# GpSimd multiplies the attention probabilities by the inverted row sums, outside thirteen supersteps of each image's clustering

**Profiler page.** One profiled execution on the slowest core, in us unless ns is written; L12 is line 12 of the kernel. 1 busy time (PEld: TensorE's weight loads), 2 busy tenths in 40 slices (PEclk: granted clock), 3 DMA queues, 4 the chain that ended last, 5 costly groups with the idle time before them and its releaser, 6 DMA issues.

```text
span 1011.9 us, 28548 instructions; the slowest of 8 cores (1008.1 to 1011.9 us)
## 1 busy us (share of the span) xinstructions
PE 914.3 (90%) x10800; PEld 612.8 (61%) x10800; DVE 680.1 (67%) x2238; ACT 634.9 (63%) x2055; POOL 235.7 (23%) x169
## 2 busy tenths in 40 slices
PE   2787889999989999999999999999999999999887
PEld 1566646676665655676666655676666656666554
DVE  5574577755778687665787677756778666666662
ACT  3130368656567769666576769765577766777773
POOL 4393000267510000266610000265620000000000
PEclk8697899999999999999999999999999999999997
DMA  7112031211212222211213132201113131212310
GB/s 175 32 36 75 9 67 39 53 46 36 53 53 61 59 68 66 53 37 46 52 35 73 43 89 66 54 15 39 46 29 57 29 76 47 60 53 54 65 28 28
DMA packets 58863, 53.16 MB, mean 53 GB/s; under 512 B 10196, under 2 KB 55960, under 8 KB 58728
## 3 DMA queue, kind: packets, MB, share of 16 engines
q1 hardware_dynamic: 57380, 50.64, 21.0%
q10 hardware_dynamic: 1348, 0.71, 0.4%
HBM read 31.11 MB, written 20.28 MB: 51 GB/s over the span
## 4 chain that ended last, share of the span: by engine, by line
PE 69%; ACT 13%; DVE 8%; issue 6%; POOL 3%; DMA 1%; ACTq 0%; DVEq 0%; POOLq 0%
PE bank L1210 13%; PE bank L1037 9%; PE bank L1199 9%; PE bank L1051 8%; PE bank L1094 8%; PE bank L1176 7%; PE bank L1045 6%; ACT prob L591 4%; ACT probT L600 4%; PE bank L1152 3%; POOL nrm L543 3%; ACT sq L626 3%; DVE prob L996 1%; DVE msc L758 1%; PE bank L1121 1%
## 5 line engine op out<-in xcount | busy, mean ns | idle before, releaser
L600 ACT ACTIVATE probT<-bank 112x512 f32<-112x512 f32 (+1 forms) x296 | 173.6, 587 | 177.6 <-PE bank L1210 177.6
L591 ACT ACTIVATE prob<-msc,nmx 128x196 f32<-128x196 f32 x588 | 264.4, 452 | 24.3 <-DVE nmx L758 15.4
L758 DVE CUSTOM_DVE_ANT_0 msc<-bank,bmask 128x196 f32<-128x196 f32 x588 | 177.0, 356 | 92.9 <-PE bank L1199 91.2
L1210 PE MATMUL bank<-id_s,prob 128*112 128x128 f32 x1176 | 186.4, 281 | 26.3 <-ACT probT L600 23.6
L543 POOL TENSOR_TENSOR nrm<-nrm,nhalf 112x16 f32<-112x16 f32 x56 | 164.8, 2960 | 51.2 <-DVE nrm L935 51.2
L1210 PEld LDWEIGHTS bank<-id_s,prob 128*112 128x112 f32 x1176 | 125.3, 134 | 83.8 <-issue 62.2
L996 DVE TENSOR_TENSOR prob<-prob,rden 128x784 f32<-128x784 f32 x148 | 144.3, 975 | 5.1
L1037 PE MATMUL bank<-xband,qk_s 96*128 96x448 f32 x336 | 140.5, 542 | 0.0
L1199 PE MATMUL bank<-kpad,qwin 32*64 32x196 f32 x2352 | 132.8, 336 | 0.8 <-DVE kpad L824 0.8
L1094 PE MATMUL bank<-wq,xtok 97*112 97x288 f32 x448 | 125.5, 419 | 6.3 <-DVE xT L878 3.7
L1176 PE MATMUL bank<-probT,vring 112*32 112x64 f32 (+1 forms) x4704 | 108.5, 225 | 20.0 <-ACT probT L600 19.6
(11 more groups left out here) (132 smaller groups left out, 991.5 us busy)
## 6 DMA issues: line engine op xcount, KB each, us to landing
vring<-value_map SPq DMA_DIRECT2D x256, 73.5 KB
value_map<-vst SPq DMA_DIRECT2D x56, 168.0 KB
out<-xbuf SPq DMA_DIRECT2D x56, 168.0 KB, 2.1
xbuf<-in_x SPq DMA_DIRECT2D x12, 672.0 KB, 6.1
xbuf<-in_x SPq DMA_DIRECT2D x4, 336.0 KB, 7.7
mask_scratch<-in_table SPq DMA_DIRECT2D x48, 1.5 KB
wq<-in_w1t ACTq DMA_DIRECT2D x2, 192.0 KB
mask_scratch<-bmask SPq DMA_DIRECT2D x1, 294.0 KB
```

The source lines that it names most:

```text
L591: last = nc.scalar.activation(prob[:, n % PROBS, j, 0:NK], msc[:, n % SCORED, j, :], ACT.Exp, bias=nmx[:, n % SCORED, j:j + 1], scale=-1.0 ...
L600: nc.scalar.activation(probT[:, d % 2, 0:m], psT[0:KA, 0:m], ACT.Copy).then_inc(s_trs.sem, 1)
L758: last = nc.vector.tensor_tensor_reduce(out=msc[:, n % SCORED, j, :], in0=psS[j][:, NK * (n % 2):NK * (n % 2) + NK], in1=bmask[:, pair, :] ...
L1210: last = mm_t(psT[0:KA, 256 * j + 128 * k:256 * j + 128 * k + 128], prob[:, (STEPS * img + d) % PROBS, j, KA * k:KA * k + KA], id_s[:, :])
```

**Starting point.**

- time, median of 3 runs: 1012.72 us (1012.67 to 1013.16)
- the profiled execution, its own time: 1013.74 us
- its span on the slowest core: 1011.9 us (all cores 1008.1 to 1011.9)
- TensorE matmuls busy: 914.3 us, 90%
- VectorE busy: 680.1 us, 67%
- ScalarE busy: 634.9 us, 63%
- GpSimd busy: 235.7 us, 23%
- chain that ended last, by engine: PE 69%, ACT 13%, DVE 8%, issue 6%, POOL 3%, DMA 1%
- busy tenths in 40 slices, PE: 2787889999989999999999999999999999999887
- the same, DVE: 5574577755778687665787677756778666666662
- the same, POOL: 4393000267510000266610000265620000000000

**Task.**

```python
# layer 0: clustering (8 heads of 32, 2x2 folds, 2x2 centres per fold)
xn = _gn(x)                                     # group norm
xq, val = conv1x1(xn, W1, b1), conv1x1(xn, Wv, bv)
cn, xn = unit(pooled centres), unit(pixels)     # divided by their norms
sim = sigmoid(beta + alpha * einsum('bmc,bnc->bmn', cn, xn))
mask = one_hot(argmax(sim, axis=1))             # the nearest centre of each pixel
agg = (einsum('bmn,bnc->bmc', sim * mask, vf) + center_values) / (mask.sum(-1) + 1)
x = x + conv1x1(einsum('bmn,bmc->bnc', sim * mask, agg), W2, b2)
# layer 1: attention of each pixel to its 7x7 surroundings (6 heads of 32)
q, k, v = qkv of _gn(x)
attn = softmax(q . k of the 49 neighbours + bias_table, axis=2)
x = x + conv1x1(sum of attn * v, proj_w, proj_b)
```

**Modification.** Three things are changed. The multiplication of superstep k's probabilities by the inverted row sums is done by GpSimd for 109 of the 148 supersteps; VectorE keeps it in supersteps 11 to 23 of images 0 to 2 (39 supersteps), where GpSimd has the next image's chunks. VectorE still inverts the row sums in all, into a buffer that is now doubled. GpSimd's program is rewritten as a list by superstep, with its older work placed at the supersteps where it falls due. And the argmax stages "minima", "firsts" and "masks" on VectorE stand behind the first bank it empties in their superstep instead of behind all of them.

```diff
+def divider(g):
+    return "dve" if g < SS * (B - 1) and CHUNKS <= g % SS < MINIMA[1] else "pool"
...
-        rden = sb("rden", [128, 4])
+        rden = sb("rden", [128, 2, 4])
...
+        def probabilities(k):
+            p = 2 * k % PROBS
+            return prob[:, p:p + 2, :, 0:NK].rearrange("p a b n -> p (a b) n")
...
-            for img in range(B):
-                inverse_std(img, 0)
+            def centres_and_chunks(img):
...
+            def rest_of_chunks(img):
                 for c in range(2, TT):
                     if img:
                         chunk(img, c)
                     inverse_norms(img, c - 2)
                 inverse_norms(img, TT - 2)
                 inverse_norms(img, TT - 1)
-                inverse_std(img, 1)
+
+            for g in range(-SS, END):
+                lay = cluster(g)
+                if lay and lay[1] == MEAN1:
+                    inverse_std(lay[0], 1)
+                if duos(g - 1) and divider(g) == "pool":
+                    k = g - 1
+                    pool.wait_ge(s_rden.sem, k + 1)
+                    four = probabilities(k)
+                    nc.gpsimd.tensor_tensor(four, four, rden[:, k % 2, :, None].broadcast_to([128, 4, NK]), ALU.mult)\
+                        .then_inc(s_norm.sem, 1)
+                if lay and lay[1] == MEAN0:
+                    inverse_std(lay[0], 0)
+                if lay and lay[1] == CENTRE:
+                    centres_and_chunks(lay[0])
+                if lay and lay[1] == CHUNKS:
+                    rest_of_chunks(lay[0])
...
+            def amid_jobs(img, k):
+                for part in range(2):
+                    if k == MINIMA[part]:
+                        argmax(img, part, "minima")
+                    if k == FIRSTS_OF[part]:
+                        argmax(img, part, "firsts")
+                    if k == MASKS[part]:
+                        argmax(img, part, "masks")
...
                     dve.wait_ge(s_exp.sem, s_exp.at(img, d + 1))
-                    if k:
+                    if k >= 2:
+                        dve.wait_ge(s_norm.sem, k - 1)
+                    nc.vector.reciprocal(rden[:, k % 2, :], den[:, k % 2, :]).then_inc(s_rden.sem, 1)
+                    if divider(g) == "dve":
                         dve.wait_ge(s_norm.sem, k)
-                    nc.vector.reciprocal(rden[:, :], den[:, k % 2, :]).then_inc(s_rden.sem, 1)
-                    dve.wait_ge(s_rden.sem, k + 1)
-                    p = 2 * k % PROBS
-                    four = prob[:, p:p + 2, :, 0:NK].rearrange("p a b n -> p (a b) n")
-                    nc.vector.tensor_tensor(four, four, rden[:, :, None].broadcast_to([128, 4, NK]), ALU.mult).then_inc(s_norm.sem, 1)
+                        dve.wait_ge(s_rden.sem, k + 1)
+                        four = probabilities(k)
+                        nc.vector.tensor_tensor(four, four, rden[:, k % 2, :, None].broadcast_to([128, 4, NK]), ALU.mult)\
+                            .then_inc(s_norm.sem, 1)
                 lay = cluster(g)
                 if lay:
                     before_jobs(*lay)
-                for job in JOBS[g]:
-                    if emptier(job) == "dve" and job not in urgent:
-                        empty(job)
+                own = [job for job in JOBS[g] if emptier(job) == "dve" and job not in urgent]
+                for job in own[0:1]:
+                    empty(job)
+                if lay:
+                    amid_jobs(*lay)
+                for job in own[1:]:
+                    empty(job)
                 if lay:
                     after_jobs(*lay)
```

More of the change, by code:

```diff
@@ L956, in after_jobs @@
                         argmax(img, part, "cosines")
[L957 to L962, removed]
                 if k == MEAN1 - 1:
```

**Effect.** Run time stayed within half a per cent, up by 0.41%.

The changed kernel takes 1017.06 us (median of 6 runs, the lowest 1015.52) against 1012.87 us before: ratio 1.0041, 95% interval 1.0029 to 1.0053. It is slower by 4.2 us. Executions in which the cores of a die ran at a lower clock throughout are left out of all comparisons; of the changed kernel's six that was one (1133.27 us). The profiled execution took 1015.52 us, its cores 1009.7 to 1013.4 us.

A forecast was written before the change was run, and what follows sets the result against it. The prediction took TensorE to bound the kernel from the first attention superstep on. Relief of 7.5 us against about 5 us of added latency gave 1012.7 - 7.5 + 5 = 1010.2 us, range 1004 to 1017.

The forecast's parts named there:

- What bounds the kernel: From the first attention superstep on, TensorE bounds the kernel; VectorE matters only where TensorE or ScalarE waits for it.
- Relief of VectorE: About 8 of ScalarE's 15.4 us waits for maxima back, some 6 reaching TensorE, plus 1 to 2 us from banks emptied sooner.
- The longer product is hidden in a typical superstep: In a typical superstep of the last image, product ready at 972.82, turned at 975.30: 1.1 us more latency is hidden.
- Price of the tight turns: Where TensorE already waited for the product, 13 times, about three should cost the added 1.1 us each.
- GpSimd's centre norms and chunks hold one product up: GpSimd's centre norms and chunks hold up one product per image a little; counted within the loss of about 5 us.
- The drain: In the last supersteps' drain, another 1 us is lost to the product's added latency.
- The moved argmax stages count as nothing: The moved argmax stages on VectorE bring nothing, since they change only the order of its work.
- The rival that it named: All 13 tight turns and those just short pay 1.1 us, ScalarE's waits hardly shrink: 1017 us; chance of slower 0.28.

**Why the prediction was wrong.**

Intervals below are counted by VectorE's reciprocals of the row sums, one per superstep; each image has them numbered from 0 to 36. The lateness is what the stretch from reciprocal 30 to 32 grew by, and the drain is what follows the last reciprocal.

**Main cause.** The change made the kernel 4.2 us slower, 1017.06 against 1012.87 us, because in one superstep of each of three images GpSimd has a power to compute when the product of the probabilities falls due. TensorE's weight load then waits 1.42 us where it waited 0.32, and behind this gap the granted clock of TensorE falls to 0.50 for up to 7 us in 17 of 24 places (8 cores, 3 images), before in none. With VectorE keeping the product in just these three supersteps the kernel took 1009.63 us. With the product as late as in the changed kernel, but the gap filled with four transposes that nobody uses, it took 1010.63 and 1011.62 us, with no fall. So some 6 us are the clock's. The lateness itself is 1.0 us per image; the normalised band, for which TensorE waits next, comes as much later as the product, and both edits leave open what each of the two costs. The 7.4 us between 1017.06 and 1009.63 are, on core 5, 6.0 us of falls and 2.6 us of lateness less a drain that was 1.2 us longer, again with the clock. Against the kernel before, core 5 of the changed kernel lost 6.0 us in falls, 3.1 us by the lateness and 1.3 us at the centres, and it gained 5.1 us by the moved argmax stages, 1.0 us in the drain and 0.6 us between reciprocals 26 and 27: 3.7 us slower.

**What bounds the kernel: right.** TensorE does. In the last image, where no clustering runs, 36 supersteps take 164.6 us with the products on either engine (before, three cores took 164.8 to 166.2).

**Relief of VectorE, 7.5 us expected: wrong, this term was close to 0.** The prediction turned ScalarE's 15.4 us of waits for maxima into 6 us for TensorE, and added 1 to 2 us for banks. ScalarE's waits shrank to 10.8 us, but not mainly by the products: to 12.2 us with the argmax stages moved alone, and to 14.0 us with the products moved alone. TensorE's waits for the turned probabilities did not shrink: 43.2 us before, 45.0 after. The step from a wait of ScalarE to a wait of TensorE was assumed, not read. All of the reordering of the argmax without any product moved takes 1006.42 us; with 106 products moved to GpSimd in addition it takes 1009.63 us, of which 1.7 us are a longer drain with a lower clock. VectorE lost over 80 us of work, and what came back of it is 0.2 us per image, between reciprocals 26 and 27 (4.4 us against 4.6).

**The longer product is hidden in a typical superstep: right.** Late in the last image it is ready at 975.89 us and turned at 977.81. The estimate was 2.1 us, scaled from another instruction; the product takes 1.49 us in the median, 1.51 in the mean. The Trainium skill, "GPSIMD Engine Reference", section 3.1, gives about 2.6 cycles per element for two inputs, which at its 1.2 GHz makes an estimate of 1.70 us for 784 elements; the measured 1.49 us is below it.

**Price of the tight turns, about 3.3 us for three places: near in its direct size, partly by luck, and wrong in kind.** The lateness at superstep 32 cost 1.0 us in each of three images. But it is not the 1.1 us of the estimate: the product is only 0.52 us longer than on VectorE, and it starts 0.80 us behind the reciprocal, as the power stands ahead of it, where late in the last image it starts 0.26 us behind. And the product is not alone: a small VectorE multiplication that the normalised band needs took 1.45 instead of 0.15 us beside it, so TensorE, when it has turned the late product, still waits 0.43 us for this band. If only the product had been late, the lateness would be about 0.6 us, an estimate from these rows (1.05 less 0.43); no run here tells the two apart. The other five waits of TensorE for GpSimd's product in images 0 to 2 (1.2 us each) cost nothing: either the interval before was as much shorter, or the wait was there before as well. What the prediction left out is that a longer gap of TensorE, there with other short gaps just ahead of it, can take the clock with it. The falls cost 3.2 to 6.3 us per core, more than the lateness itself (about 3 us). The trace of before showed that TensorE was already short of work there: it was busy 5.53 of 7 us, and 4.90 of 7 with the change.

**GpSimd's centre norms and chunks hold one product up: right that it is held, wrong that this costs.** The kernel lost 0.4 to 0.5 us per image between reciprocals 8 and 16, about the size expected, but that is luck. The held product was ready at 182.33 us and turned at 184.17. TensorE waited 0.41 us for something else: the scaled centres, whose instruction on VectorE took 2.28 us instead of 0.75 as it now started together with GpSimd's chunk instructions.

**The drain, 1 us lost to the longer product: wrong.** It took 15.6 to 16.4 us in the changed kernel and 17.3 to 17.5 before (16.2 on one core). That is no gain of GpSimd either. It goes with the clock, whichever engine makes the products: in the 16 us behind the last reciprocal the mean granted clock was 0.68 on core 1 before (VectorE) and also with superstep 32 put back (GpSimd in the last image, 17.6 us on core 5), and 0.89 with the argmax stages moved alone (VectorE, 15.8 us) and on core 0 of the changed kernel (GpSimd, 15.6 us). Why the clock is low for longer in some of these drains stays open; differences of 1 to 2 us between the kernels are not to be put down to their edits.

**The moved argmax stages count as nothing: wrong.** They are worth 1.7 us per image, 5.1 us in all; alone they made the kernel faster by 6.4 us (1006.42 us, ratio 0.9936), of which 1.6 us came in the drain. Their minima now fill 1.61 us in which VectorE waited for a bank, and the maxima of the next superstep are no longer behind them. The prediction reasoned that an order changes no work; but the order of work around a wait changes what is idle. Without this gain the products on GpSimd alone made it 1021.08 us.

The prediction of 1010.2 us thus missed a gain of about 5 us and invented one of 7.5, and it missed the loss of about 6 us in the clock. The rival that it named, all 13 tight turns paying for 1017 us, gave the measured time by luck: its sum does not come out (13 times 1.1 us on 1012.7 are 1027 us, not 1021), only 3 turns paid, and then the clock paid more.

**What to carry to other kernels.**

Moving over 80 us of work off an engine that does not bound the kernel gained next to nothing here, and its price stood in a few places: where the new engine was already taken when the work fell due (3 of 109), and where instructions of the relieved engine now ran into the other's. Where TensorE is already short of work for some microseconds, an additional gap of a microsecond can cost several in clock; a few cheap matmuls put into the gap are a quick test of it. Before work is moved between engines, try its order: work that does not need the bank can take the idle time of a wait for it.

**What the runs showed of the hardware.**

An instruction of VectorE can be held up by one of GpSimd. The 96x2 multiplication of the minus mean took 0.15 us in the kernel before and 1.45 us when it started 0.06 us behind a product of GpSimd; where the centres are scaled, the median rose from 748 to 2280 ns, and the normalisation into the band (xband), 503 ns in the median in both kernels, had a longest of 1682 against 514 ns. The rows of the scaling:

```profile
L931 DVE SCALAR_TENSOR_TENSOR cent<-rcn,cent x4: 415/748/749, 31.0 to 643.9; 16x256 f32<-16x256 f32 x4
```

```profile
L961 DVE SCALAR_TENSOR_TENSOR cent<-rcn,cent x4: 413/2280/2282, 29.5 to 643.4; 16x256 f32<-16x256 f32 x4
```

(Before and after; count, then minimum, median and maximum in ns.) The Trainium skill, "SBUF — State Buffer", section "Who interferes with whom", says that a VectorE instruction with two SBUF inputs contends with a GpSimd instruction that reads SBUF, and that the later one waits for the whole of the other. The 1.45 us against 0.15 agree: the instruction ended when the product did. So does the scaling, which began 0.04 us behind the first of four chunk instructions and ended 0.27 us behind the last. But not every such pair shows it: in the kernel before, VectorE's product began 0.08 us behind GpSimd's power of 0.69 us and took 0.97 us as elsewhere. VectorE does not bound the kernel, and still both holds reached TensorE: it waited 0.41 us for the scaled centres, and at superstep 32 0.43 us for the band that the held multiplication feeds. What they cost was not run apart.

The clock did not fall at every gap of the same length: in the changed kernel core 0 kept it in image 0 behind 4.76 busy us of 7, where core 5 lost it behind 4.90, and with the products alone moved no core lost it in image 0 and all lost it in images 1 and 2. What decides between them stays open. The clock also fell where the change has no part: for a short stretch in the first supersteps with attention on every core of every kernel, and in the kernel before on one core in the last image, where 36 supersteps took 166.2 us instead of 164.6.
